# Part of the adjacency loads issued from ScalarE's DMA queue, eight tiles ahead

## The chip, the cores and the metric

One Trainium2 chip, all 8 of its cores. Each core runs the same program on its own 1250 rows of the output; nothing is exchanged between cores. The metric is the device time of the slowest core in microseconds, as the median of several executions.

## What is computed

A graph layer with a residual: layer norm and relu of x, two linear maps, a product with a dense 10000 x 10000 adjacency matrix in float32, relu, and x added back.

```python
def reference(x, adj, item_feat, W_item, b_item, W_user, b_user):
    user = jnp.maximum(_layernorm(x, axis=-1), 0.0)
    h = item_feat @ W_item.T + b_item          # 10000 x 128
    b = user @ W_user.T + b_user               # 10000 x 128
    return x + jax.nn.relu(adj @ h + b)
```

x and item_feat are 10000 x 128. The product adj @ h is nearly all of the work and of the bytes: the 400 MB of adj, 50 MB for each core.

## The kernel before

A core computes its output transposed, 128 x 1250, in three PSUM banks (`sums`, 512 + 512 + 226 columns) that stay open from the first tile to the last. The adjacency of its 1250 users is laid out by item: 78 tiles of 128 items x 1250 users, and a tail of 16 items. Tiles 0 to 71 are one "piece" each; the last six tiles are cut by bank into nine pieces, 81 in all.

Each piece goes through three engines. ScalarE (ACT) writes its high part (`high_piece`, L312: a copy that rounds float32 to the short format of fast products, into `high_ring`, 8 slots). VectorE (DVE) writes its low part (`low_piece`, L370: raw minus high, into `low_ring`, 6 slots). TensorE (PE) then adds three products to the three banks: high part with the high part of h, high part with the low part of h, low part with the high part of h, nine matmuls for a tile (L448). h itself is made on the chip in 13 groups of six tiles, a few tiles ahead of its use: items by weights on PE (L441), bias on DVE (L359), high part on ACT (L309), low part on DVE (L366). The user side (layer norm on ACT, L348; transposes on PE, L478; copies on ACT, L340) lies between tiles 5 and 18.

The raw adjacency stands in `a_ring`, 12 slots of one tile. All transfers are issued by SyncE (SP) in one queue, in the order of the program: the first weights and items, x, further weights, then the loop over `LOADS` (L290). A load is one tile (0 and 1), a pair of tiles (2 and 3 up to 58 and 59; 29 pairs), or one piece (from tile 60 on). `load_pieces` (L278) waits until `low_done` says that DVE is through with the tile that stood in the slots twelve tiles earlier (from tile 56 on the window narrows to six), then issues the transfer; its landing raises `a_in` of that load by 16, and ACT waits for that in `high_piece`. In the same loop SP issues the item loads of h (`load_items`, placed by `LOAD_BEFORE`, waiting for `h_multiplied`) and, behind the load with tile 9, the small load of the tail.

So the order of the engines is written out by hand: ACT, DVE and PE each walk over the pieces in order, with the work for h and for the users set between given pieces, and a wait in one engine's program holds all that stands behind it. On ACT the loop is: high part of piece i; at i = 0 a square root for the layer norm; the high part of a group of h where due; then user copies and layer-norm activations where due (behind pieces 5 to 12).

Of the kernel before, what the change touches and what calls it, by code (L numbers as in the profile page):

```python
# [19 lines left out]
P = 128  # L20
# [29 lines left out]
LOADS = [(t,) for t in range(2)] + [(t, t + 1) for t in range(2, TILES - 18, 2)]  # L50
LOADS += [(i,) for i in range(TILES - 18, N_PIECES)]
N_LOADS = len(LOADS)
LOAD_OF = [load for load, pieces in enumerate(LOADS) for _ in pieces]
assert [i for pieces in LOADS for i in pieces] == list(range(N_PIECES))

A_UNITS, HIGH_UNITS, LOW_UNITS = 12, 8, 6

# [59 lines left out]
def piece_cols(piece):  # L117
    return len(piece.tiles) * piece_width(piece)


def pitch(cols):
    return -(-cols // 64) * 64


def load_cols(load):
    return sum(piece_cols(PIECES[i]) for i in LOADS[load])


BLOCK_AT = [sum(P * pitch(load_cols(load)) for load in range(n)) for n in range(N_LOADS + 1)]


def pieces_before(i, units):

    return max(i + 1 - units, 0)


def raw_window(i):

    return max(A_UNITS // 2, min(A_UNITS, A_UNITS - (i - (TILES - 24)) // 2))


def raw_at(i):

    first = LOADS[LOAD_OF[i]][0]
    return first % A_UNITS * UNIT + sum(piece_cols(PIECES[k]) for k in range(first, i))
# [22 lines left out]
def build(nc, adj_blocks, adj_tail, x_rows, item_groups, first_cols, later_cols, out):  # L168
    ctx = ExitStack()
    with ctx:  # L170
        def sb(name, shape, dt=F32):
            return ctx.enter_context(nc.sbuf_tensor(name, shape, dt))

        def sem(name):
            return ctx.enter_context(nc.semaphore(name))


        a_ring = sb("a_ring", [P, A_UNITS * UNIT])
# [36 lines left out]
        a_in = [sem(f"a_in{s}") for s in range(A_UNITS)]  # L215
# [8 lines left out]
        low_done = sem("low_done")  # L224
# [22 lines left out]
        def ring(tensor, units, i):  # L247

            at = i % units * UNIT
            return tensor[:, at:at + piece_cols(PIECES[i])]  # L250

        def raw(i):
            return a_ring[:, raw_at(i):raw_at(i) + piece_cols(PIECES[i])]

        def group(tensor, slots, g):

            at = g % slots * GROUP_COLS
            return tensor[:, at:at + GROUP_SIZES[g] * HID]
# [5 lines left out]
        def round_groups(r):  # L264
            return range(r * ROUND, min((r + 1) * ROUND, XG))

        def round_cols(r):
            return slice(round_groups(r).start * P, round_groups(r).stop * P)

        @block.sync  # L270
        def _(sp):
            def load_items(g):
                if g > ITEM_SLOTS:
                    sp.wait_ge(h_multiplied, g - ITEM_SLOTS + 1)
                sp.dma_start(group(item_ring, ITEM_SLOTS, g),  # L275
                             item_groups[g * P:(g + 1) * P, :]).then_inc(item_in[g % ITEM_SLOTS], 16)

            def load_pieces(load):  # L278
                pieces, cols = LOADS[load], load_cols(load)
                window = raw_window(pieces[-1])  # L280
                if pieces_before(pieces[-1], window):
                    sp.wait_ge(low_done, pieces_before(pieces[-1], window))
                source = adj_blocks[BLOCK_AT[load]:BLOCK_AT[load + 1]].rearrange("(p c) -> p c", p=P)[:, 0:cols]
                at = raw_at(pieces[0])
                sp.dma_start(a_ring[:, at:at + cols], source).then_inc(a_in[load % A_UNITS], 16)  # L285

            sp.dma_start(first[:, :], first_cols).then_inc(first_in, 16)  # L287
            sp.dma_start(xr[:, :], x_rows).then_inc(x_in, 16)  # L288
            sp.dma_start(later[:, :], later_cols).then_inc(later_in, 16)  # L289
            for load, pieces in enumerate(LOADS):  # L290
                for g in range(1, GROUPS):
                    if LOAD_BEFORE[g] in pieces:
                        load_items(g)
                load_pieces(load)
                if TAIL_LOAD in pieces:
                    sp.wait_ge(bias_row_set, 1)
                    sp.dma_start(tail_raw[0:TAIL, :], adj_tail).then_inc(tail_in, 16)
            for b in range(BANKS):
                sp.wait_ge(bank_finished, b + 1)
                cols = slice(BANK_AT[b], BANK_AT[b] + WIDTHS[b])  # L300
                sp.dma_start(out[:, cols], xo[:, cols]).then_inc(out_stored, 16)
            sp.wait_ge(out_stored, BANKS * 16)

        @block.scalar
        def _(act):
            def high_h(g):

                act.wait_ge(h_summed, g + 1)
                nc.scalar.activation(group(h_high, H_SLOTS, g), group(h_sum, SUM_SLOTS, g),  # L309
                                     ACT.Copy).then_inc(h_high_done, 1)  # L310

            def high_piece(i):  # L312
                act.wait_ge(a_in[LOAD_OF[i] % A_UNITS], (LOAD_OF[i] // A_UNITS + 1) * 16)
                if pieces_before(i, HIGH_UNITS):
                    act.wait_ge(piece_used, pieces_before(i, HIGH_UNITS))
                nc.scalar.activation(ring(high_ring, HIGH_UNITS, i), raw(i),  # L316
                                     ACT.Copy).then_inc(high_done, 1)


            act.wait_ge(eps_set, 1)  # L320
            nc.scalar.activation(std[:, 0:1], eps[:, :], ACT.Sqrt)
            for r in range(ROUNDS):
                cols = round_cols(r)
                act.wait_ge(x_t_done, r + 1)
                nc.scalar.activation(xo[:, cols], sums[r][:, 0:cols.stop - cols.start],  # L325
                                     ACT.Copy).then_inc(x_t_copied, 1)
            high_h(0)
            for i in range(N_PIECES):
                high_piece(i)
                if i == DEVIATION:  # L330
                    act.wait_ge(moments_done, 1)
                    nc.scalar.activation(std[:, :], mean_var[:, :, 1], ACT.Sqrt, bias=eps[:, 0:1]).then_inc(std_done, 1)
                for g in range(1, GROUPS):
                    if H_AFTER[g] == i:
                        high_h(g)
                for r in range(ROUNDS):
                    cols = round_cols(r)
                    if NORMAL_ROUNDS[r] == i:
                        act.wait_ge(normal_t_done, r + 1)
                        nc.scalar.activation(user_t[:, cols], aux[:, 0:cols.stop - cols.start],  # L340
                                             ACT.Copy).then_inc(user_done, 1)
                    if NORMAL[r] == i:

                        act.wait_ge(shift_done, 1)
                        act.wait_ge(x_t_done, ROUNDS)
                        for g in round_groups(r):
                            rows = xr[:, g * HID:(g + 1) * HID]
                            last = nc.scalar.activation(rows, rows, ACT.Relu, bias=shift[:, g:g + 1],  # L348
                                                        scale=rstd[:, g:g + 1])
                        last.then_inc(normal_done, 1)  # L350
# [226 lines left out]
```

## Time and profile before

| | |
|---|---|
| Median of 3 runs | 183.32 us (183.18 to 183.48) |
| The profiled execution | 183.34 us |
| Its span on the slowest core, 6 | 181.6 us (all cores: 179.2 to 181.6) |
| PE busy | 170.1 us, 94% |
| DVE busy | 139.3 us, 77% |
| ACT busy | 111.9 us, 62% |
| DMA queue of SP | 56.76 MB, 94.1% of 16 engines' span |
| ACT idle ahead of its high parts, for landings | 45.5 us, 38 times |
| SP idle ahead of its loads, for DVE's low parts | 138.9 us, 45 times |

Times in the rows are microseconds from the start of the span. PE is TensorE's matmuls, PEld its weight loads; a name like `high_ring<-a_ring` says what an instruction writes and reads, and the L number is the line of the kernel. "Chain that ended last" follows the work back from the last instruction to what released each step. A row of the timeline gives start, duration, engine, line and operation, how many instructions were merged, and in brackets the idle time ahead and what ended it. Busy PE is modelled from pipelined matmuls.

### The profile page before, as it was taken

The page shows a single profiled execution, that of the slowest core. Times are in us where ns is not written, and L with a number is a line of the kernel's source. Part 1 is how long each engine was busy: PE and PEld are TensorE (multiplying, and loading weights), DVE is VectorE, ACT ScalarE, POOL GpSimd, SP SyncE. Part 2 cuts the span into 40 slices and gives each one's busy share as a digit, 9 for nine tenths or more (in the row PEclk, how much of TensorE's full clock was granted, in tenths as well). Part 3 has the DMA queues.
Part 4 walks back from the last instruction along what each step waited for, and adds up shares of the span by engine and source line. Part 5 has one row for each costly group of instructions (what it writes and reads, how often), then busy time and mean ns, then how long its engine had stood idle before and what let it go on. Part 6 is the DMA issues. An engine that isn't in the chain of part 4 may idle for free.

```text
span 181.6 us, 2409 instructions; the slowest of 8 cores (179.2 to 181.6 us)
## 1 busy us (share of the span) xinstructions
PE 170.1 (94%) x899; PEld 142.9 (79%) x899; DVE 139.3 (77%) x136; ACT 111.9 (62%) x113; POOL 0.2 (0%) x4
## 2 busy tenths in 40 slices
PE   6549599999999999999999999999999999999993
PEld 4538498897777887788888888888888888888882
DVE  3375397876799669628969979698888997988591
ACT  3081589746973765664756565666767676687730
POOL 0000000000000000000000000000000000000000
PEclk9987969999999999699999999999999999999999
DMA  6999999999999999999999999999999999999812
GB/s 188 240 324 319 326 346 333 328 330 343 336 336 334 339 331 338 349 342 328 346 322 321 332 351 343 321 354 333 342 327 294 359 347 331 327 334 316 283 60 83
DMA packets 10123, 56.90 MB, mean 313 GB/s; under 512 B 1136, under 2 KB 1648, under 8 KB 6400
## 3 DMA queue, kind: packets, MB, share of 16 engines
q1 hardware_dynamic: 10112, 56.76, 94.1%
q8 instruction: 7, 0.11, 0.2%
q14 instruction: 4, 0.03, 0.1%
HBM read 56.11 MB, written 0.64 MB: 313 GB/s over the span
## 4 chain that ended last, share of the span: by engine, by line
PE 83%; DMA 8%; ACT 2%; SPq 2%; DVE 2%; issue 1%; ACTq 0%
PE sums L448 71%; PE h_ps L441 9%; DMA a_ring<-adj_blocks 8%; ACT high_ring L316 2%; PE sums L512 1%; DVE low_ring L374 1%; PE sums L517 1%; SPq L285 1%; PE aux L478 1%; SPq L275 1%; DVE h_low L366 0%; SPq L289 0%; SPq L288 0%; DVE xo L383 0%; SPq L287 0%
## 5 line engine op out<-in xcount | busy, mean ns | idle before, releaser
L374 DVE TENSOR_TENSOR low_ring<-a_ring,high_ring 128x1250 fp32r<-128x1250 f32 (+3 forms) x81 | 111.2, 1407 | 20.1 <-ACT high_ring L316 19.7
L316 ACT ACTIVATE high_ring<-a_ring 128x1250 fp32r<-128x1250 f32 (+3 forms) x81 | 94.6, 1205 | 46.2 <-DMA a_ring<-adj_blocks 45.5
L448 PE MATMUL sums<-high_ring,h_high 128*128 128x512 f32 (+1 forms) x234 | 61.0, 367 | 4.7 <-ACT high_ring L316 4.7
L448 PE MATMUL sums<-low_ring,h_high 128*128 128x512 f32 (+1 forms) x234 | 59.6, 363 | 0.3 <-DVE low_ring L374 0.3
L448 PE MATMUL sums<-high_ring,h_low 128*128 128x512 f32 (+1 forms) x234 | 59.2, 360 | 0.0
L448 PEld LDWEIGHTS sums<-high_ring,h_high 128*128 128x128 f32 x234 | 39.4, 194 | 12.1 <-issue 5.9
L448 PEld LDWEIGHTS sums<-low_ring,h_high 128*128 128x128 f32 x234 | 39.1, 194 | 8.6 <-DVE low_ring L374 1.6
L448 PEld LDWEIGHTS sums<-high_ring,h_low 128*128 128x128 f32 x234 | 39.0, 193 | 7.2
L359 DVE TENSOR_TENSOR h_sum<-h_ps,first 128x768 f32<-128x768 f32 x13 | 12.4, 954 | 10.2 <-PE h_ps L441 10.1
L441 PE MATMUL h_ps<-first,item_ring 128*128 128x128 f32 x144 | 19.2, 287 | 0.0
L441 PEld LDWEIGHTS h_ps<-first,item_ring 128*128 128x128 f32 x144 | 18.2, 203 | 0.6
L366 DVE TENSOR_TENSOR h_low<-h_sum,h_high 128x768 fp32r<-128x768 f32 x13 | 12.4, 951 | 0.8 <-ACT h_high L309 0.8
L309 ACT ACTIVATE h_high<-h_sum 128x768 fp32r<-128x768 f32 x13 | 10.8, 834 | 2.7 <-DVE h_sum L359 2.7
L325 ACT ACTIVATE xo<-sums 128x512 f32<-128x512 f32 (+1 forms) x3 | 1.4, 526 | 7.1 <-PE sums L478 7.1
L395 DVE BATCH_NORM_STATS2 stats<-xr 128x6 f32<-128x128 f32 x10 | 2.1, 281 | 4.6 <-DMA xr<-x_rows 4.6
L484 PE MATMUL aux<-warm 128*128 128x512 f32 x7 | 3.4, 651 | 1.5 <-DVE warm L389 1.5
L340 ACT ACTIVATE user_t<-aux 128x512 f32<-128x512 f32 (+1 forms) x3 | 1.6, 528 | 4.8 <-PE aux L478 4.8
L348 ACT ACTIVATE xr<-xr,shift,rstd 128x128 f32<-128x128 f32 x10 | 4.1, 481 | 0.0
L383 DVE SCALAR_TENSOR_TENSOR xo<-sums,xo 128x512 f32<-128x512 f32 (+1 forms) x3 | 1.8, 589 | 2.6 <-PE sums L448 2.6
L484 PEld LDWEIGHTS aux<-warm 128*128 128x128 f32 x7 | 2.1, 324 | 2.0 <-DVE warm L389 1.5
L478 PE MATMUL sums<-later,xr 128*128 128x128 f32 x10 | 1.3, 275 | 1.9 <-DMA later<-later_cols 1.9
L478 PEld LDWEIGHTS sums<-later,xr 128*128 128x128 f32 x10 | 1.1, 141 | 2.0 <-issue 2.0
(24 smaller groups left out, 19.4 us busy)
## 6 DMA issues: line engine op xcount, KB each, us to landing
a_ring<-adj_blocks SPq DMA_DIRECT2D x29, 1250.0 KB, 19.5
a_ring<-adj_blocks SPq DMA_DIRECT2D x14, 625.0 KB, 9.1
item_ring<-item_groups SPq DMA_DIRECT2D x12, 384.0 KB, 19.8
a_ring<-adj_blocks SPq DMA_DIRECT2D x6, 512.0 KB, 6.7
xr<-x_rows SPq DMA_DIRECT2D x1, 640.0 KB, 6.1
first<-first_cols SPq DMA_DIRECT2D x1, 512.0 KB, 3.8
out<-xo SPq DMA_DIRECT2D x2, 256.0 KB, 2.1
a_ring<-adj_blocks SPq DMA_DIRECT2D x1, 339.0 KB, 5.9
```

The source lines that it names most:

```text
L275: sp.dma_start(group(item_ring, ITEM_SLOTS, g), item_groups[g * P:(g + 1) * P, :]).then_inc(item_in[g % ITEM_SLOTS], 16)
L309: nc.scalar.activation(group(h_high, H_SLOTS, g), group(h_sum, SUM_SLOTS, g), ACT.Copy).then_inc(h_high_done, 1)
L316: nc.scalar.activation(ring(high_ring, HIGH_UNITS, i), raw(i), ACT.Copy).then_inc(high_done, 1)
L348: last = nc.scalar.activation(rows, rows, ACT.Relu, bias=shift[:, g:g + 1], scale=rstd[:, g:g + 1])
L359: nc.vector.tensor_tensor(group(h_sum, SUM_SLOTS, g).rearrange("p (t h) -> p t h", t=n), h_ps[g % 2][:, 0:n * HID].rearrange("p (t h) -> p ...
L366: nc.vector.tensor_tensor(group(h_low, H_SLOTS, g), group(h_sum, SUM_SLOTS, g), group(h_high, H_SLOTS, g).bitcast(F32), ALU.subtract).then ...
L374: nc.vector.tensor_tensor(ring(low_ring, LOW_UNITS, i), raw(i), ring(high_ring, HIGH_UNITS, i).bitcast(F32), ALU.subtract).then_inc(low_do ...
L395: last = nc.vector.bn_stats(stats[:, g, :], xr[:, g * HID:(g + 1) * HID])
L441: last = nc.tensor.matmul(h_ps[g % 2][:, cols], items[:, cols], w_item, start=True, stop=True)
L448: return nc.tensor.matmul(sums[b][:, 0:WIDTHS[b]], weights[:, at:at + HID], moving[:, lo:hi], start=start, stop=stop)
L478: last = nc.tensor.transpose(to[:, k * P:(k + 1) * P], xr[:, g * HID:(g + 1) * HID], ident)
L484: nc.tensor.matmul(aux[:, 0:WIDTHS[0]], warm[:, 0:P], warm[:, :], start=True, stop=True)
```

## The change

Loads 5, 7, ... 29 (every second pair: tiles 8 and 9, 12 and 13, to 56 and 57; thirteen pairs) are skipped by SP and issued by ACT in its own DMA queue. ACT issues the pair that begins with tile t right behind the high part of tile t - 8, after a wait until DVE is through with the tiles whose slots the pair takes. The transfers themselves, the ring and the semaphores stay; SP still issues all other loads in their order.

```diff
+ACT_LEAD = 8
+ACT_LOADS = [load for load in range(5, N_LOADS, 2) if len(LOADS[load]) == 2]
@@ in the loop of SP over LOADS
-                load_pieces(load)
+                if load not in ACT_LOADS:
+                    load_pieces(load)
@@ in the program of ACT
+            def load_pair(load):
+
+                pieces, cols = LOADS[load], load_cols(load)
+                if pieces_before(pieces[-1], A_UNITS):
+                    act.wait_ge(low_done, pieces_before(pieces[-1], A_UNITS))
+                source = adj_blocks[BLOCK_AT[load]:BLOCK_AT[load + 1]].rearrange("(p c) -> p c", p=P)[:, 0:cols]
+                at = raw_at(pieces[0])
+                act.dma_start(a_ring[:, at:at + cols], source).then_inc(a_in[load % A_UNITS], 16)
             for i in range(N_PIECES):
                 high_piece(i)
+                for load in ACT_LOADS:
+                    if LOADS[load][0] - ACT_LEAD == i:
+                        load_pair(load)
```

## Rows read from the trace of the kernel before

**Rows 1.** Busy time by stretch: PE, PEld, DVE, ACT, POOL; PEclk, DMA share, GB/s

```profile
13.00:20.00 7.00, 6.24 (x30) 5.20 (x29) 3.06 (x5) 1.50 (x3) 0.00 (x0) 0.78 1.02 328
80.00:130.00 50.00, 50.00 (x287) 43.33 (x286) 41.39 (x33) 31.39 (x29) 0.00 (x0) 1.00 1.00 335
130.00:172.00 42.00, 42.00 (x227) 35.84 (x226) 36.12 (x29) 30.20 (x27) 0.00 (x0) 1.00 0.99 328
```

**Rows 2.** Page, chain that ended last, share of the span by line

```profile
PE sums L448 71%; PE h_ps L441 9%; DMA a_ring<-adj_blocks 8%; ACT high_ring L316 2%; PE sums L512 1%; DVE low_ring L374 1%; PE sums L517 1%; SPq L285 1%; PE aux L478 1%; SPq L275 1%; DVE h_low L366 0%; SPq L289 0%; SPq L288 0%; DVE xo L383 0%; SPq L287 0%
```

**Rows 3.** The same chain in order of time: start, us, what

```profile
4.58 15.33 DMA a_ring<-adj_blocks
...
74.01 6.95 PE sums L448 x27
...
82.30 10.35 PE sums L448 x54
...
152.54 25.91 PE sums L448 x135
```

**Rows 4.** Waits: who for whom, us in total, times, longest

```profile
ACT high_ring L316 <- DMA a_ring<-adj_blocks: 45.5, 38, 5.4
...
PE sums L448 <- ACT high_ring L316: 4.7, 3, 2.4
```

**Rows 5.** Core 4, timelines of ACT and PE around tile 56

```profile
135.59 2.39 ACT L316 ACTIVATE high_ring<-a_ring 128x1250 fp32r<-128x1250 f32 x2 [2.50 <-DMA a_ring<-adj_blocks]
...
136.99 0.82 PE L448 MATMUL sums<-high_ring,h_high 128*128 128x512 f32 x3 [0.80 <-ACT high_ring L316]
```

**Rows 6.** Span and granted clock of two cores

```profile
core 4: 181.0 us, clock 0.991
...
core 6: 181.6 us, clock 0.972
```

**Rows 7.** Timeline of SP's queue, loads of tiles 8 to 13

```profile
7.49 0.56 SPq L285 DMA_DIRECT2D a_ring<-adj_blocks  x1
...
8.82 7.64 SPq L285 DMA_DIRECT2D a_ring<-adj_blocks  x2
```

**Rows 8.** DMA issues (KB, us to landing) at 5.33, 6.11, 7.49, 8.82; last store

```profile
a_ring<-adj_blocks SPq DMA_DIRECT2D x1, 1250.0 KB, 18.6
...
a_ring<-adj_blocks SPq DMA_DIRECT2D x1, 1250.0 KB, 21.3
...
a_ring<-adj_blocks SPq DMA_DIRECT2D x1, 1250.0 KB, 25.5
...
a_ring<-adj_blocks SPq DMA_DIRECT2D x1, 1250.0 KB, 27.9
...
out<-xo SPq DMA_DIRECT2D x1, 113.0 KB, 2.3
```

**Rows 9.** Timeline of ACT: high parts of tiles 0, 2, 4, 6, 8

```profile
11.26 1.26 ACT L316 ACTIVATE high_ring<-a_ring 128x1250 fp32r<-128x1250 f32 x1
...
19.94 2.38 ACT L316 ACTIVATE high_ring<-a_ring 128x1250 fp32r<-128x1250 f32 x2 [5.41 <-DMA a_ring<-adj_blocks]
...
24.33 2.37 ACT L316 ACTIVATE high_ring<-a_ring 128x1250 fp32r<-128x1250 f32 x2
...
28.14 1.24 ACT L316 ACTIVATE high_ring<-a_ring 128x1250 fp32r<-128x1250 f32 x1
...
33.47 1.23 ACT L316 ACTIVATE high_ring<-a_ring 128x1250 fp32r<-128x1250 f32 x1
```

**Rows 10.** Line 285, issues of adjacency: duration ns min/median/max, first and last start

```profile
L285 SPq DMA_DIRECT2D a_ring<-adj_blocks x52: 327/328/795, 2.1 to 169.2; - x52
```

**Rows 11.** Page: queues (packets, MB, share of engines' span); DMA issues (KB, landing)

```profile
q8 instruction: 7, 0.11, 0.2%
...
a_ring<-adj_blocks SPq DMA_DIRECT2D x29, 1250.0 KB, 19.5
```

**Rows 12.** Timeline of PE: start of tile 8

```profile
35.35 0.81 PE L448 MATMUL sums<-high_ring,h_high 128*128 128x512 f32 x3
```

## The prediction

> **What bounds the kernel now.** The table by stretch comes first: the DMA engines are at 0.99 to 1.02 in each of its stretches from 13 us to 172 us, at 328 to 335 GB/s, and TensorE (PE) has no idle time from 80 us on [rows 1]. Two resources are full at once, so the chain of waits has to say which one sets the end. By line it is products, 71% and 9%, and 8% of landings of adjacency [rows 2]. In order of time these 8% are one transfer, issued at 4.58 us and 15.33 us long (tiles 2 and 3, landed at 19.91); then PE follows to the end: 10.35 us for 54 products at 82.30, 25.91 us for the last 135, that is 0.192 us each without a gap [rows 3]. ACT waits 45.5 us for landings and PE only 4.7 us for ACT [rows 4]: later tiles arrive just ahead of PE, and only the early ones hold it. So after one early landing PE sets the end, and what it lost at the start it never gets back: a microsecond there is a microsecond at the end. DMA trails close behind. On core 4 ACT sees tiles 56 and 57 after waiting 2.50 us, at 135.59, and PE idles 0.80 us for them at 136.99 [rows 5].
>
> The sum is made on the profiled execution: 183.34 us, of which 181.6 are its span (1.7 lie outside), against a median of 183.32. Its slowest core, 6, lost time to the clock: 27 products took 6.95 us from 74.01, half of the 10.35 us for 54 would be 5.17, so 1.8 us; the granted clock of that core is 0.972. The next core, 4, ends at 181.0 [rows 3, 6].
>
> **The change part by part.** Thirteen pairs (tiles 8 and 9, 12 and 13, to 56 and 57) leave SP's queue and are issued from ACT's, each behind ACT's high part of the tile eight before. Bytes and sizes stay; the last pair's ring window is twelve tiles instead of eleven, which lets it go earlier and costs nothing. The item loads and the tail load, which stand in the same loop of SP, stay in SP's queue and in their order.
>
> First pair. SP issued tiles 8 and 9 at 7.49 us and they landed 25.5 us later, at 33.0; ACT used them at 33.47, right in their turn [rows 7 to 9]. Now ACT issues them behind the high part of tile 0, which starts at 11.26 and takes 1.26 [rows 9]: at 11.3 to 12.5, plus up to 0.8 for the issue (SP's take 0.33 to 0.80 [rows 10]) and at most 2.3 us to the first byte, the whole time of a 113 KB store from issue to landing [rows 8]. So they move from about 14 us, when SP's queue still holds tiles 2 and 3 and what stands before them: (19.9 - 14) x 328 GB/s = 1.9 MB at most, 1.6 MB if the last microsecond is landing [rows 1, 3]. The pair is 1250 KB, 1.28 MB. If the engines give the two queues equal turns, both move 1.28 MB in the next 7.8 us, the pair is in at about 22, and tiles 2 and 3, which had 0.3 to 0.6 MB left, land later by just the bytes that passed them: 1.28 MB / 328 GB/s = 3.9 us. ACT had waited 5.41 us for them [rows 9], so nothing covers the delay: ACT, then PE, start tile 2 3.9 us later. Tiles 4 and 5 landed at 23.9 (5.33 + 18.6) with ACT taking them at 24.33, and 6 and 7 at 27.4 (6.11 + 21.3) with ACT at 28.14 [rows 8, 9]: both shift by the same 3.9 and stay just ahead.
>
> How two queues share an engine the trace of before can't show for loads, as there is one. Its ends: in order of issue (nothing overtakes tile 2, the first rival) and overtaking in full (3.9 us). The nearest row speaks for overtaking: instruction fetches have their own queue, and seven packets took 0.2% of 16 engines' span, 0.8 us each, beside loads that land 19.5 us after their issue, so with five of 3.9 us queued [rows 11]. I take 3.9. The Trainium skill, DMA: Bandwidth & Descriptors, "Queues, rings and completion order", says that an engine goes round between the queues that have work, packet by packet; by it the sum would have the same 3.9 us, and in order of issue it would have 2.6.
>
> The issues on ACT. Thirteen of 0.33 to 0.80 us [rows 10], 4 to 10 us in all. ACT's 45.5 us of waiting for landings [rows 4] covers most. Where ACT works without a pause, from 24.33 to 34.7 [rows 9], two fall in, behind tiles 4 and 8; between nothing (the sequencer issues while the activation before runs) and 1.6 us, I take 0.3. SP gets the same issues back, which is worth nothing: its queue waits for ring space.
>
> The second pair, 12 and 13, starts to move at about 30 (24.33 + 3.9 + 2) and takes half the rate from the end of tiles 6 and 7, due at 31.3 (27.4 + 3.9): at most 1.3 us more, 32.6 against the 32.0 to 32.3 at which ACT now wants them. I take 0, and 0.6 as the end.
>
> The wait on ACT: for low parts up to the tile eleven before, with every later high part, h_high and user_t queued behind it, and VectorE and PE behind those. When ACT has done tile t-8, VectorE has three tiles to go before it holds ACT; I price it at 0, and at 1 us if it ever comes while PE has no tile in hand.
>
> Later SP pairs. With a pair overtaking, each SP pair lands up to 3.9 us later than now, and by a third of a pair more, 1.2 us, where I let the next ACT pair be moving already; PE is 3.9 us later too, so it stays as close to its tiles as now. That is 0, up to 1.2 us where PE had less than a microsecond in hand. From tile 58 on, order and bytes are as before, and PE has 4 us more in hand. The wait at tile 56 (0.80 on core 4) goes, as that pair now lands early [rows 5]; it lies on a core that isn't the slowest (4, not 6), and I take 0.3 off for it and for core 6's clock, which may not drop again. What is late next is PE itself, up to the end.
>
> Sum: 3.9 + 0.3 + 0 + 0 + 0 - 0.3 = 3.9; 183.3 + 3.9 = 187.2 us.
>
> **The rivals.**
> In order of issue (0.10). ACT's pair waits behind all that SP issued before. Tiles 10 and 11, issued at 8.82, landed at 36.7 (27.9 later) [rows 7, 8]; now 8 and 9 come in that place, 3.2 us after ACT wants them at 33.47. PE began tile 8 at 35.35, 0.65 us after ACT's end at 34.7 [rows 9, 12], so it loses 2.6 us; later pairs, each one place late, cost 0 to 0.9 more. 185.9 to 186.8. Against it: the packets of the other queue.
>
> ACT's pairs get too small a turn (0.14). At a third of 328 GB/s a pair takes 11.7 us, and one is due every four tiles, 8 us of PE. They fall behind until the ring stops SP, and PE waits for them: half to one pair's time (3.9 us) more than the forecast, 189 to 191. Both queues together moving less than one does would end there too: at 5% less, 120 us of transfers take 6 us longer, 2 more than PE is late by. For it: core 4 shows PE with nothing in hand at tile 56 [rows 5]. Against it: each queue always has a load to go, and equal turns give ACT's pair 7.8 us, inside the 8.
>
> No change (0.05). The Trainium skill's same page, "Issuing engines are not separate DMA queues", says that issuing from several engines only saves the time of issue. As a mechanism here: if ACT's packets go only where SP's leave room, until tiles 6 and 7 are in at 27.4, no early tile is delayed, and the pair has 5.6 us x 328 GB/s = 1.8 MB of room before ACT wants it: 183.3. It decides if fewer than 0.15 MB pass before 27.4 (the 0.45 us that tiles 4 and 5 have to spare). The engines' share of 1.02 at this time leaves no such room [rows 1].
>
> Faster (0.05). The pinch at tile 56: if the start shifts by less than what its removal gives, core 4 ends 0.8 us earlier, and without core 6's clock loss the slowest core too, 182.5. It decides below a delay of 0.8 us at tile 2, that is 0.26 MB overtaking; I reckon with 1.28.
>
> **How the numbers follow.** 0.66 for the forecast, whose own range is 185.8 to 188.8: at the low end the pair starts to move later, passes tile 4 instead of tile 2 in part, and the 0.45 us of tile 4 and the 0.8 us of the pinch come off (2.6 in all); at the high end 1.6 us, the highest single price above, comes on top. A clock loss as on core 6, 1.8 us, after the longer idle time of PE ahead of tile 2 would lie above that. 185.0 to 190.3 takes in the order of issue and half of the small turn. Chances, with 0.2% as what a measurement of this kernel can tell: slower 0.66 + 0.10 + 0.14 = 0.90, the same 0.05, faster 0.05.
>
> **What would show it.** Right: ACT's idle time ahead of tile 2 grows from 5.41 to about 9 us; the high part of tile 2 starts near 23.8, that of tile 8 follows tile 7 without a wait; ACT's pairs land in 8 to 10 us, SP's in about 20; PE has no gap from 55 us on and the same 0.192 us per product. Wrong: tile 2 at 20 us (no overtaking), or waits of PE for ACT after 55 us of over 1 us (a small turn, or less rate: under 325 GB/s from 80 to 130 us).

## The result and the profile after

The changed kernel takes 189.19 us (188.88 to 189.36, 4 runs) against 183.25 us for the kernel before in the same comparison: 1.033 times as long, 95% interval 1.031 to 1.035. The forecast was 187.2 us with a range of 185.0 to 190.3; the sign is right and 2 us of the size were missed. The profiled execution took 188.88 us, 5.5 more than that of before. The ratios leave out two executions that ran in a slower state, one of 208.3 us with the item loads on ACT and one of 188.1 us of the kernel before.

Spans and granted clocks of three cores; the slowest is now core 4 [rows 6]:

```profile
core 1: 186.1 us, clock 0.954
...
core 4: 187.1 us, clock 0.973
...
core 7: 184.4 us, clock 0.981
```

Busy time by stretch on core 4, columns as in [rows 1]:

```profile
13.00:20.00 7.00, 6.16 (x29) 4.97 (x28) 3.01 (x4) 1.49 (x2) 0.00 (x0) 0.76 1.01 344
80.00:130.00 50.00, 47.72 (x261) 40.88 (x260) 37.88 (x31) 28.54 (x27) 0.00 (x0) 0.97 1.00 334
130.00:172.00 42.00, 42.00 (x235) 36.19 (x234) 37.62 (x30) 28.70 (x26) 0.00 (x0) 1.00 0.93 289
```

The transfers are as fast as before as long as they are wanted: 334 GB/s from 80 to 130 us against 335 (336 on core 4 itself). So here two queues move as much as one, and the loss is not one of rate. But PE, full in that stretch before, now lacks 2.28 us in it. From 130 us on the engines are no longer full (0.93) while PE is: there PE is late and nothing waits for data.

The chain that ended last on core 4, in order of time:

```profile
4.75 18.38 DMA a_ring<-adj_blocks
...
24.55 3.33 PE sums L464 x9
...
54.88 20.93 DMA a_ring<-adj_blocks
...
79.97 24.94 DMA a_ring<-adj_blocks
...
104.94 1.25 ACT high_ring L320
...
106.33 3.40 PE sums L464 x9
109.73 1.34 PE h_ps L457 x12
111.07 10.37 PE sums L464 x54
```

Two things differ from [rows 3]. The first landing, tiles 2 and 3, comes at 23.13 instead of 19.91 (20.11 on core 4). And the chain goes back to landings a second time: tiles 26 and 27 (54.88), then 38 and 39, issued by SP at 79.97 and landed at 104.92, 24.9 us later. The page gives transfers 34% of the chain now, where landings had 8% [rows 2].

The same two places in PE's timeline, with the idle time ahead of each in brackets:

```profile
24.55 1.19 PE L464 MATMUL sums<-high_ring,h_high 128*128 128x512 f32 x2 [4.97 <-ACT high_ring L320]
...
106.33 1.38 PE L464 MATMUL sums<-high_ring,h_high 128*128 128x512 f32 x3 [2.28 <-ACT high_ring L320]
```

ACT's timeline around the first two issues:

```profile
11.09 0.38 ACTq L330 DMA_DIRECT2D a_ring<-adj_blocks  x1
11.11 1.25 ACT L320 ACTIVATE high_ring<-a_ring 128x1250 fp32r<-128x1250 f32 x1
...
23.16 2.38 ACT L320 ACTIVATE high_ring<-a_ring 128x1250 fp32r<-128x1250 f32 x2 [8.29 <-DMA a_ring<-adj_blocks]
...
27.32 0.34 ACTq L330 DMA_DIRECT2D a_ring<-adj_blocks  x1
27.55 2.37 ACT L320 ACTIVATE high_ring<-a_ring 128x1250 fp32r<-128x1250 f32 x2
```

The first issue goes out at 11.09, before the high part that stands ahead of it in the program has begun, and ACT computes on while it lasts. The idle time ahead of tile 2 grew from 5.41 us [rows 9] to 8.29 (on core 4 it was 4.68 before). The thirteen issues together:

```profile
L330 ACTq DMA_DIRECT2D a_ring<-adj_blocks x13: 334/334/377, 11.1 to 119.8; - x13
```

The queues of the page, and its DMA issues (KB each, median us to landing):

```profile
q1 hardware_dynamic: 8240, 40.11, 67.0%
q10 hardware_dynamic: 1872, 16.64, 25.8%
...
a_ring<-adj_blocks SPq DMA_DIRECT2D x16, 1250.0 KB, 20.4
a_ring<-adj_blocks ACTq DMA_DIRECT2D x13, 1250.0 KB, 12.7
...
item_ring<-item_groups SPq DMA_DIRECT2D x12, 384.0 KB, 23.7
```

How the two queues share the engines, in two stretches of core 4 (packets, MB, share of the engines' time; q1 is SP's queue, q10 ACT's): from 11 to 15 us all packets are q1's; the first two lines below are 16 to 21 us, the others 38 to 43 us.

```profile
q10 hardware_dynamic: 89, 0.89, 51.1%
q1 hardware_dynamic: 90, 0.79, 48.9%
...
q10 hardware_dynamic: 146, 1.27, 68.6%
q1 hardware_dynamic: 148, 0.54, 37.8%
```

While both queues have work the turns are equal to within two packets: 89 and 90, 146 and 148. The Trainium skill (DMA: Bandwidth & Descriptors, "Queues, rings and completion order") says that each engine goes round between the queues that have work, packet by packet; the trace agrees. Equal turns are equal bytes only while both queues hold adjacency rows of 10000 bytes. In the second stretch SP's queue holds an item load, whose rows are 3072 bytes, and gets 0.54 MB while ACT's gets 1.27.

Averaged over the eight cores, from the PE timelines of both profiled executions:

| | before | after | more |
|---|---|---|---|
| PE starts tile 2 | 21.2 | 24.5 | 3.3 |
| PE starts tile 14 | 48.8 | 53.1 | 4.3 |
| PE starts tile 71 | 165.1 | 170.8 | 5.7 |
| span | 180.3 | 185.8 | 5.5 |

Of the 1.4 us between tiles 14 and 71, 0.55 are waits ahead of products (0.72 us of idle time a core against 0.16); the rest fits the clock. After tile 14 five cores have a stretch at half clock (1.2 instead of 2.4 GHz), before it was one; each costs 1.7 us, (5 - 1) x 1.7 / 8 = 0.85.

### The profile page after: what moved, and what is told of

It reads as the page before. It is cut to its first block, busy times and chain, and to the rows that moved or that the text cites. A ratio compares the mean times of both kernels' runs of the same rounds, so it can differ in the third digit from the quotient of the medians.

```text
span 187.1 us, 2409 instructions; the slowest of 8 cores (184.4 to 187.1 us)
## 1 busy us (share of the span) xinstructions
PE 170.5 (91%) x899; PEld 143.0 (76%) x899; DVE 138.3 (74%) x136; ACT 110.3 (59%) x113; POOL 0.2 (0%) x4
## 3 DMA queue, kind: packets, MB, share of 16 engines
q10 hardware_dynamic: 1872, 16.64, 25.8%
## 4 chain that ended last, share of the span: by engine, by line
PE 53%; DMA 34%; ACT 3%; DVE 3%; issue 2%; SPq 2%; ACTq 0%; DVEq 0%
PE sums L464 47%; DMA a_ring<-adj_blocks 34%; PE h_ps L457 5%; ACT high_ring L320 3%; DVE low_ring L390 2%; SPq L278 1%; PE aux L494 1%; SPq L288 1%; DVE h_low L382 0%; SPq L292 0%; SPq L291 0%; DVE xo L399 0%; SPq L290 0%; ACTq L330 0%; ACT user_t L356 0%
## 5 line engine op out<-in xcount | busy, mean ns | idle before, releaser
L320 ACT ACTIVATE high_ring<-a_ring 128x1250 fp32r<-128x1250 f32 (+3 forms) x81 | 93.1, 1201 | 49.1 <-DMA a_ring<-adj_blocks 48.9
L457 PE MATMUL h_ps<-first,item_ring 128*128 128x128 f32 x144 | 18.1, 275 | 0.0
L457 PEld LDWEIGHTS h_ps<-first,item_ring 128*128 128x128 f32 x144 | 17.0, 192 | 0.6
L457 PEld LDWEIGHTS h_ps<-first 128*128 128x128 f32 x12 | 2.8, 333 | 0.2
L457 PE MATMUL h_ps<-first 128*128 128x128 f32 x12 | 2.7, 412 | 0.0
## 6 DMA issues: line engine op xcount, KB each, us to landing
a_ring<-adj_blocks ACTq DMA_DIRECT2D x13, 1250.0 KB, 12.7
```

Of the source, the lines that this page charges most:

```text
L457: last = nc.tensor.matmul(h_ps[g % 2][:, cols], items[:, cols], w_item, start=True, stop=True)
```

## The experiments

The chips of the three groups of runs differ: the kernel before took 185.5 us in the first two and 183.4 us in the third. So each run is read as a ratio to the kernel before on its own chip.

**Order alone, one queue.** The kernel before; SP issues tiles 8 and 9 ahead of 2 and 3, and ACT issues nothing.

```diff
-                load_pieces(load)
+                if load == 2:
+                    load_pieces(5)
+                if load != 5:
+                    load_pieces(load)
```

> The kernel before with one queue, but SP issues tiles 8 and 9 ahead of tiles 2 and 3; nothing else changes and ACT issues nothing. Overtaking theory: the order of the bytes alone does it, tiles 2 and 3 land 3.9 us later (24 us), tiles 4 to 7 too, from tile 10 on all is as before: PE ends 3.0 to 3.9 us later, 186.0 to 187.2 us, without waits after tile 14. Rival, a second queue is what costs: 183.2 to 184 us.

1.016 (1.010 to 1.021), 188.6 us against 185.5. PE's timeline on its slowest core, 5:

```profile
26.79 1.38 PE L451 MATMUL sums<-high_ring,h_high 128*128 128x512 f32 x3 [4.55 <-ACT high_ring L319]
```

All eight cores wait for tile 2 like this, 3.1 to 6.0 us, and none waits over 0.3 us after it. On average tile 2 starts at 25.6 us, against 21.9 in the next run, which is on the same chip and leaves the order as it was. So no second queue is needed for the first part of the loss: bytes that pass tile 2 are enough. With 3.1 us it is about half of what the change costs (5.9 and 6.9 us in its two comparisons, on other chips).

**ACT's issues without the bytes.** SP issues all loads again; ACT keeps its waits and issues, but each moves a few bytes into a tile that nothing reads.

```diff
-                if load not in ACT_LOADS:
-                    load_pieces(load)
+                load_pieces(load)
...
-                source = adj_blocks[BLOCK_AT[load]:BLOCK_AT[load + 1]].rearrange("(p c) -> p c", p=P)[:, 0:cols]
-                at = raw_at(pieces[0])
-                act.dma_start(a_ring[:, at:at + cols], source).then_inc(a_in[load % A_UNITS], 16)
+                source = adj_blocks[BLOCK_AT[load]:BLOCK_AT[load + 1]].rearrange("(p c) -> p c", p=P)[:, 0:32]
+                n = ACT_LOADS.index(load)
+                act.dma_start(spare[:, n * 32:n * 32 + 32], source).then_inc(spare_in, 16)
```

> SP issues all loads again, as in the kernel before; ACT keeps its thirteen waits and thirteen issues in the same places, but each moves only 128 bytes a row (16 KB) into a tile of its own that nothing reads. Overtaking theory (the pair's bytes go ahead of tiles 2 and 3 and of later SP pairs): no pair moves on ACT's queue, so the time is that of the kernel before, 183.2 to 183.8 us, and tile 2 starts at 21 us. Rival, the issues and waits on ACT hold its high parts: most of the loss stays, 186 to 189 us.

1.009 (1.006 to 1.012), which fits neither. The dummy rows, 128 of 128 bytes each, are packets of their own, and PE of seven cores waits 0.3 to 1.3 us at tiles 44, 50 or 56. The second try moves 16 rows of 32 bytes.

> As the run in which ACT keeps its waits and issues and SP does all loads, but each dummy transfer is only 16 rows of 32 bytes (one packet on each engine) instead of 128 rows of 128 bytes. If the 1.6 us of that run came from its small packets in engines that are full anyway: 183 to 184 on a chip where before is 183, ratio 0.998 to 1.003. If they are the price of ACT's issues and waits: 1.006 to 1.012 again.

1.001 (0.999 to 1.003). The DMA packets of the two, the larger dummies first:

```profile
DMA packets 11995, 57.12 MB, mean 306 GB/s; under 512 B 3008, under 2 KB 3520, under 8 KB 8272
```

```profile
DMA packets 10539, 56.91 MB, mean 313 GB/s; under 512 B 1552, under 2 KB 2064, under 8 KB 6816
```

So thirteen waits and issues on ACT cost nothing that can be measured. The first try has 1872 packets more than the kernel before, the second 416; whether they are its 1% is not shown, as the two runs were on different chips and the kernel before was not profiled on the first.

**Which pair is the first to pass.** The change, but the first one or two of ACT's pairs go back to SP, so that ACT begins with tile 12 or with tile 16.

```diff
-ACT_LOADS = [load for load in range(5, N_LOADS, 2) if len(LOADS[load]) == 2]
+ACT_LOADS = [load for load in range(7, N_LOADS, 2) if len(LOADS[load]) == 2]
@@ and, in the other kernel
+ACT_LOADS = [load for load in range(9, N_LOADS, 2) if len(LOADS[load]) == 2]
```

> The change, but tiles 8 and 9 go back to SP; ACT's first pair is 12 and 13. Overtaking theory: tiles 2 and 3 land at 20 us again instead of 23.1, so the first 3.2 us of PE come back; but the pair 12 and 13 still passes what SP has issued then (tiles 6 and 7 or 10 and 11), and SP's later pairs land as late as in the changed kernel while PE is earlier, so PE waits for them later: 185.5 to 188 us. Rival, the whole loss is the pair at the start: 183.2 to 184 us.

> The change from tiles 16 and 17 on; the first two of ACT's pairs go back to SP. Overtaking theory: the start is that of the kernel before up to tile 14 (PE at 49 us); SP's pairs 18, 22, ... then land 4 to 5 us later than there, where PE has 5 us in hand at tile 18 and about 1 us at tile 50, so PE waits 2 to 4 us in all between tiles 18 and 54: 185 to 187.5 us. Rival, all of it is lost at the start: 183.2 to 184 us.

1.027 (1.022 to 1.033) from tile 12 on, 1.031 (1.024 to 1.038) from tile 16 on: the loss does not go away when the start is left alone, and it is larger than expected, in the first run barely. PE's timeline, slowest core of the first:

```profile
39.60 1.38 PE L464 MATMUL sums<-high_ring,h_high 128*128 128x512 f32 x3 [4.41 <-ACT high_ring L320]
```

and of the second:

```profile
53.00 1.38 PE L464 MATMUL sums<-high_ring,h_high 128*128 128x512 f32 x3 [3.74 <-ACT high_ring L320]
```

Tile 2 starts at 20.9 to 22.7 us in both, as before. The wait has moved to an SP pair ahead of the first ACT pair: tile 8 where ACT begins with 12 (2.9 to 4.4 us on the eight cores), tile 14 where it begins with 16 (2.9 to 4.5 us). I had expected small waits spread to tile 54. Instead the first pair that overtakes makes a pair that it passes late at once: tiles 8 and 9 land 3.5 us later and tiles 14 and 15 5.1 us later (means of the cores) than in the first run with dummies, on the same chip; the bytes of a pair take 3.9 us. What PE has in hand there, under 2 us, is used up. Both of these pairs also stand right behind an item load in SP's queue, which these two runs can't tell apart; the pair at tile 6 in the next runs does not, and PE waits for it too.

**A shorter lead.** Pairs issued six tiles ahead instead of eight; then the same from tile 16 on only.

```diff
-ACT_LEAD = 8
+ACT_LEAD = 6
@@ and, in the second, also
-ACT_LOADS = [load for load in range(5, N_LOADS, 2) if len(LOADS[load]) == 2]
+ACT_LOADS = [load for load in range(9, N_LOADS, 2) if len(LOADS[load]) == 2]
```

> The changed kernel with each of ACT's pairs issued behind the high part of the tile six before instead of eight. ACT's pairs took 12.7 us to land, six tiles take PE 11.7. Overtaking theory: a pair lands about when it is wanted instead of 4 us or more early, so it passes less of SP's; tile 2 isn't passed any more (first issue behind tile 2), the first SP pair behind it is passed by half to a whole pair: PE loses 2 to 4 us, 1.010 to 1.022 of before. Rival, the loss is from two queues sharing the engines, whenever the pair is issued: 1.03 as before. If ACT's pairs come late instead, PE waits at tiles 8, 12, 16: over 1.03.

> ACT's pairs from tiles 16 and 17 on only, each six tiles ahead: no pair passes an early tile, and a pair lands about when it is wanted. Overtaking theory: nearly no loss, the SP pair 14 and 15 is passed by at most half a pair with 1.5 us to spare: 1.000 to 1.012 of before. Rival, two queues in the steady part cost by themselves: 1.02 to 1.03, as with eight tiles from 16 on.

1.013 (1.007 to 1.019), against 1.042 (1.034 to 1.049) for the unchanged change on the same chip. From tile 16 on: 1.015 (1.013 to 1.018), more than the 1.012 expected at most. PE's timeline of the first, core 0:

```profile
34.63 1.38 PE L464 MATMUL sums<-high_ring,h_high 128*128 128x512 f32 x3 [4.05 <-ACT high_ring L320]
```

and of the second, core 4:

```profile
51.06 1.38 PE L464 MATMUL sums<-high_ring,h_high 128*128 128x512 f32 x3 [2.40 <-ACT high_ring L320]
```

With six tiles and all pairs PE waits at tile 6, 0.9 to 4.1 us; from 16 on again at tile 14, 2.0 to 3.0 us on every core against 2.9 to 4.5 with eight. After that neither has a wait over 0.6 us. A pair that is issued nearer to its use costs less. That even the start from 16 on cost 2 to 3 us I had not expected: SP's pair 14 has less to spare than the pair behind it takes away.

**The change again, and the turns of the item loads.** The changed kernel as it is; with nine item loads moved to ACT's queue, ten tiles earlier in its program; and with every item load split into halves of the columns.

```diff
-                    if LOAD_BEFORE[g] in pieces:
+                    if g < 4 and LOAD_BEFORE[g] in pieces:
@@ in the program of ACT
+                act.dma_start(group(item_ring, ITEM_SLOTS, g),
+                              item_groups[g * P:(g + 1) * P, :]).then_inc(item_in[g % ITEM_SLOTS], 16)
...
+                for g in range(4, GROUPS):
+                    if LOAD_BEFORE[g] - 10 == i:
+                        load_items(g)
@@ and, in the other kernel
+                half = GROUP_COLS // 2
+                for k in range(2):
+                    sp.dma_start(group(item_ring, ITEM_SLOTS, g)[:, k * half:(k + 1) * half],
+                                 item_groups[g * P:(g + 1) * P, k * half:(k + 1) * half]).then_inc(item_in[g % ITEM_SLOTS], 16)
```

> The changed kernel as it is, as the measure for the three runs beside it on this chip. Both theories: 1.03 times the kernel before, about 3 us lost up to tile 14 and 1 to 4 us (waits and the lower clock behind them) at an SP pair between tiles 10 and 50.

> The changed kernel with the item loads from the fourth group on (nine loads of 384 KB, rows of 3 KB) issued by ACT too, ten tiles earlier in its program. Theory of turns (an item row of 3 KB uses up a turn of SP's queue while ACT's takes 10 KB, so SP's pairs come late again and again): SP's queue keeps pairs only, its pairs land in 20 us or less also at tiles 38 and 50, the waits there go; the loss at tile 2 stays: 1 to 2 us faster than the changed kernel, 1.020 to 1.027 of before. Rival, the waits at tiles 38 and 50 come from ACT's pair lying early in the ring whatever the items do: the same time as the changed kernel within 0.5 us.

> The changed kernel with each item load split into two of half the columns (rows of 1.5 KB, twice as many turns of SP's queue, same bytes). Theory of turns: SP's pairs behind items come 1 to 2 us later still, more waits of PE between tiles 10 and 50: 1 to 3 us slower than the changed kernel. Rival, bytes only count: the same within 0.5 us. Its control is the same split in the kernel before, in another run.

1.042 (1.034 to 1.049) for the change, more than the 1.033 on the chip of the first comparison; 1.031 (1.026 to 1.036) with the items on ACT, 1.038 (1.032 to 1.044) with halves. Landings of the pairs with the items on ACT:

```profile
a_ring<-adj_blocks SPq DMA_DIRECT2D x16, 1250.0 KB, 13.6
a_ring<-adj_blocks ACTq DMA_DIRECT2D x13, 1250.0 KB, 17.0
```

and PE's timeline there, core 3:

```profile
121.42 0.82 PE L473 MATMUL sums<-high_ring,h_high 128*128 128x512 f32 x3 [2.78 <-ACT high_ring L320]
```

The move of the items did what was meant: SP's pairs land after 13.6 us instead of 21.0, ACT's after 17.0 instead of 13.1, and the waits at tiles 38 and 50 are gone. But PE now waits at tile 44, one of ACT's pairs, 1.4 to 2.9 us on seven of eight cores, and up to 0.9 us at tile 20. So the theory that the item rows' turns make the later loss fell, at least as a cause by itself: they decide which queue is late, not that one is.

The traces show what goes with it. A load is in when the last of its packets is, and the sixteen engines do not keep step. In the changed kernel tiles 38 and 39 land 4.0 us (mean of the cores) after SP's queue has moved as many adjacency rows as its pairs up to there hold, tiles 50 and 51 4.9 us; in the kernel before it is 2.4 and 2.0. Both stand right behind an item load in SP's queue, as do 14 and 26 with 2.3 and 3.6; SP's pairs 30, 34, 42 and 46, which do not, have 2.1 to 2.5. With the items on ACT the lags of 38 and 50 are 0.8 and 1.4, and ACT's pairs 20, 32 and 44 have 3.6 to 4.5, its others 0.7 to 2.2. So PE's waits lie at pairs with long lags, and these change queue with the items. They are not the length of the rows alone, as halves leave 5.1 and 4.7; why the engines drift apart no run shows.

Halves added 1536-byte rows and no time that can be told from the change; their control, the same split in the kernel before, was not run. Whether the items on ACT are worth the 1% between the medians stays open, as the intervals touch.

**The kernel before on the chip of the last group, and the reverse move.** The second loads 384 KB of items behind tiles 2 and 3 instead of ahead of them, and moves their product on PE from tile 3 to tile 5.

```diff
-LOAD_BEFORE = [None, 2] + [piece_before(g, LOAD_LEAD) for g in range(2, GROUPS)]
-H_BEFORE = [0, 2] + [piece_before(g, H_LEAD) for g in range(2, GROUPS)]
+LOAD_BEFORE = [None, 2, 4] + [piece_before(g, LOAD_LEAD) for g in range(3, GROUPS)]
+H_BEFORE = [0, 2, 5] + [piece_before(g, H_LEAD) for g in range(3, GROUPS)]
```

> The kernel before, for its profile on this chip: tile 2 at 21 to 22 us, tile 14 at 49 us, waits of PE at tiles 44 to 56 of 0.5 to 1.5 us where its chip's DMA is slower; it says how much of the later waits in the other runs is the chip's and not the change's.

> The kernel before, but the item load of the third group moves from ahead of tiles 2 and 3 to ahead of tiles 4 and 5, with its product on PE from tile 3 to tile 5. The reverse of the overtaking: 384 KB less ahead of tile 2, so it lands 1.2 us earlier. If the early order alone set the time: 1.2 us faster than before. As DMA has only 0 to 1 us in hand at tiles 50 to 71, I expect most of it to be lost there: 0 to 0.6 us faster, ratio 0.996 to 1.000.

The kernel before: 182.84 us, tile 2 at 20.6 to 21.6, tile 14 at 48.1 to 49.7, and no wait of PE over 0.3 us behind tile 14. The waits at tiles 44 to 56 that were expected from it are not there; the chips of the first two groups, where it takes 185.5 us, were not profiled with it. The reverse move: 1.002 (1.000 to 1.005), no gain. PE and DVE of core 3:

```profile
31.46 0.83 PE L448 MATMUL sums<-low_ring,h_high 128*128 128x512 f32 x3 [1.28 <-DVE low_ring L374]
```

```profile
29.08 0.96 DVE L359 TENSOR_TENSOR h_sum<-h_ps,first 128x768 f32<-128x768 f32 x1 [2.27 <-PE h_ps L441]
```

Tile 2 started 0.5 us earlier on average, and the edit made a wait of its own: DVE's bias of that group stands behind low part 4 and now waits 2.27 us for the later product, so low part 5 is late and PE idles 1.3 us on every core. This says nothing on what an earlier tile 2 alone would bring. No version beat the kernel before.

## Why the prediction was right, and where it was off

**First pair, 3.9 us: right in kind, 0.6 too large.** The delay of tile 2 was 3.3 us, and the run with one queue shows that it comes from the order of the bytes. ACT's pair had its first packets later than I put it (none before 15 us, issue at 11.09), and landed at 24.28, behind tile 2 at 23.13, not at 22. Its pairs need 12.7 us to land, not 8 to 10. Only the part of the pair that was through by then passed tile 2: on core 4, 87 of its 128 rows were under way before the last of tiles 2 and 3, 0.87 MB or 2.7 us at 328 GB/s, where PE was 3.0 us late. The rest passed tiles 4 and 5, where PE was late already.

**Equal turns: right.** 89 packets to 90. Both rivals that needed another order, in order of issue and a third of the rate, are out. "No change" fell with them. The Trainium skill, DMA: Bandwidth & Descriptors, says under "Issuing engines are not separate DMA queues" that issuing from several engines only saves the time of issue. The trace agrees on the rate, 334 GB/s; but the same engines served the bytes in another order, and that cost 3%.

**The issues on ACT, 0.3 us: measured at nothing.** 1.001 (0.999 to 1.003) with the waits and issues in place. In the changed kernel they go out while the activation ahead of them waits or runs (11.09 and 27.32 above).

**The second pair, 0: too low.** I held it against tiles 6 and 7 only, and those came in time. But behind them SP has an item load, the tail and tiles 10 and 11, and these share with ACT's second pair and the start of its third. On core 4 they landed at 40.12 and ACT took them with 0.08 us of waiting; on cores 3 and 6 PE waited 1.78 and 0.85 us for tile 10. With the half clock after the longer wait ahead of tile 2 (on average 3.5 us of the stretch between tiles 2 and 14, 0.9 before), PE lost another 1.0 us there.

**Later SP pairs, 0, with 1.2 us as the end: the step that failed.** I argued that each SP pair is late by one pair's bytes and PE as late, so that nothing changes between them. But SP's delays add up from one turn of the ring to the next, as its issue waits until DVE is through with the pair twelve tiles earlier. In the kernel before, core 4 shows tiles 38 and 39 issued at 76.02 and 21.5 us on their way:

```profile
76.02 0.33 SPq L285 DMA_DIRECT2D a_ring<-adj_blocks  x1
```

```profile
a_ring<-adj_blocks SPq DMA_DIRECT2D x1, 1250.0 KB, 21.5
```

After the change SP issued them at 79.97, 3.9 us later, because tiles 26 and 27 had come 3.9 us later, and they took 24.9 us: 7.4 us later in all, where PE was 3.1 us later. From 80 to 105 us ACT's queue moved 3.78 MB to SP's 4.41: tiles 36 and 37, issued 3.8 us ahead of SP's pair, all of 40 and 41, and 116 of the 128 rows of 44 and 45. PE waited 2.28 us there, 0.6 us at tile 38 on core 0, and at tile 50 on three cores 0.5 to 1.0 us. "PE has no gap from 55 us on" was wrong, and a wait of over 1 us there is what the prediction had named as a sign against it. ACT's pairs from tile 12 on now land 11.2 us before PE begins them (median of all cores, 4.4 before): bytes that came early and were not needed yet. SP's pairs from 14 to 54 keep 5.4 us (4.8 before), so the argument holds for most of them and fails for the latest. That the pinch at tile 56 would go was right; no core waits there.

**The clock, -0.3 together with the pinch: wrong sign.** I reckoned with one loss less; behind tile 14 there were four more. On core 4 the stretch at half clock follows the wait ahead of tile 38: its nine products take 3.40 us instead of 1.73, 1.7 us. On four cores it lies behind the product of the tail, at 78 us (below).

For core 4, against its own 181.0 us before: 3.0 (start, tile 14 at 52.0 against 49.0) + 2.3 (tile 38) + 1.7 (clock) - 0.8 (pinch) = 6.2; measured 6.1. Over the cores the spans grew by 5.5 us, and the start, which the forecast had, is 3.3 of them; that the rest, which it put at nothing, stayed small enough for the stated range is luck, as 189.2 us lies above the forecast's own range of 185.8 to 188.8. The rival with the small turn had named waits of PE for a late queue, but for ACT's pairs and by an unequal share; the late ones were SP's, by an equal one.

## What to carry to other kernels

A second queue does not add rate when the DMA engines are full; it takes the order of landing out of your hands. Before moving a load to it, count the bytes that will pass the next transfer that the bound engine waits for: the bound engine pays for them where the passing starts, unless it holds as much time in hand, and may pay again later. And here the DMA engines shared by packets, so the queue with short rows fell behind the one with long rows. A load moved to its own queue should not be issued earlier than its own landing time asks for: six tiles ahead instead of eight took the loss from 4.2% to 1.3%; fewer were not tried.

## What was not expected of the hardware

Behind the tail's product (17 rows of weights, tile 24) the clock fell to half on four of eight cores. Core 1, PE's timeline and the stretch from 76 to 84 us:

```profile
76.34 2.36 PE L528 MATMUL sums<-tail_raw,tail_weights 17*128 17x512 f32 x6
78.64 1.38 PE L464 MATMUL sums<-high_ring,h_high 128*128 128x512 f32 x3
```

```profile
76.00:84.00 8.00, 8.00 (x29) 5.63 (x27) 5.40 (x5) 5.58 (x5) 0.00 (x0) 0.79 0.99 318
```

The three products behind it take 1.38 us; at full clock they take 0.75. In the kernel before the same product stands at the same tile, and one core of eight (core 6 at 74.01, [rows 3]) lost its clock behind it; the run with one queue and the order changed had it on four cores. On all cores of the three runs PE had no wait over 0.3 us between tile 14 and this product; why it falls on some cores and not on others stays open, and no run tried the product elsewhere. It is worth 1.7 us on a core that has it.

A transfer issued by ACT began to move 3.5 to 5.6 us after its issue in the thirteen cases of core 4 (its first packet against its issue), with the engines full of SP's packets and in some cases, the 5.6 among them, with ACT's own pair before it still under way; I had put 2.3 us at most.
